# Graph layer on one core: the messages' half of z made transposed in PSUM

**Profile.** The page is one execution under the profiler, slowest core; times in us unless marked ns, Lnnn a source line. Parts: engine busy times, 40 slices in busy tenths (PEclk is TensorE's granted clock), DMA queues, the critical chain, the costliest instruction groups (busy, mean ns, idle before and its releaser), DMA issues.

```text
span 1950.2 us, 46969 instructions
## 1 busy us (share of the span) xinstructions
PE 1797.9 (92%) x12157; PEld 1637.4 (84%) x12353; DVE 1532.6 (79%) x2537; ACT 695.7 (36%) x911; POOL 1438.1 (74%) x1529
## 2 busy tenths in 40 slices
PE   8699999999999999998999999999999999988998
PEld 6598888888888888888888888888888888888887
DVE  7567877878788887787878887887787887876886
ACT  4433333333333333333333333333333333333332
POOL 6667777777777777777777777777777777777771
PEclk8799999999999999999999999999999999999999
DMA  9567677677766776766776767777767677676773
GB/s 308 150 155 176 172 181 179 171 181 180 183 177 175 182 179 173 181 181 171 189 180 176 181 177 176 184 178 181 180 172 182 180 179 185 172 180 166 177 182 81
DMA packets 165957, 346.61 MB, mean 178 GB/s; under 512 B 41366, under 2 KB 92244, under 8 KB 165684
## 3 DMA queue, kind: packets, MB, share of 16 engines
q0 software_dynamic: 72208, 196.57, 40.3%
q1 hardware_dynamic: 86004, 143.02, 28.1%
q10 hardware_dynamic: 7472, 3.94, 0.9%
HBM read 327.38 MB, written 16.00 MB: 176 GB/s over the span
## 4 chain that ended last, share of the span: by engine, by line
PE 36%; SPq 26%; DMA 17%; issue 10%; DVE 6%; ACTq 3%; ACT 1%; DVEq 0%
DMA lhs<-in_dst_rows 16%; SPq L879 15%; PE zp L1258 13%; PE mp L1283 7%; PE sum_p L1297 6%; SPq L869 4%; PE mp L1275 4%; SPq L901 2%; SPq L898 2%; DVE msgs L1138 2%; SPq L896 2%; ACTq L879 2%; DVE acts L1128 2%; ACTq L869 1%; PE sum_p L1301 1%
## 5 line engine op out<-in xcount | busy, mean ns | idle before, releaser
L968 POOL DMA_INDIRECT gath<-src_table,idx x837 | 792.6, 947 | 260.0 <-issue 246.5
L968 POOL DMA_INDIRECT xs<-src_table,idx x646 | 611.7, 947 | 205.6 <-issue 190.3
L1258 PE MATMUL zp<-rhs,lhs 128*128 128x256 f32 x3126 | 745.5, 382 | 0.0
L1258 PEld LDWEIGHTS zp<-rhs,lhs 128*128 128x128 f32 x3126 | 569.8, 192 | 62.7
L1021 ACT COPY aT<-mp 128x512 f32<-128x512 f32 x391 | 228.7, 585 | 1050.4 <-PE mp L1275 1003.0
L1283 PE MATMUL mp<-w_square,aT 128*128 128x128 f32 x3126 | 417.8, 277 | 44.8 <-ACT aT L1021 31.5
L1032 ACT ACTIVATE sig<-zp 128x1024 f32<-128x1024 f32 x391 | 400.0, 1023 | 141.6 <-DVE zp L1115 82.2
L1283 PEld LDWEIGHTS mp<-w_square,aT 128*128 128x128 f32 x3126 | 417.9, 194 | 10.3
L1297 PE MATMUL sum_p<-hot,msgs 128*128 128x64 f32 x3126 | 394.3, 269 | 1.1 <-DVE msgs L1138 1.0
L1297 PEld LDWEIGHTS sum_p<-hot,msgs 128*128 128x128 f32 x3126 | 382.4, 192 | 3.1 <-DVE msgs L1138 1.7
L1090 DVE TENSOR_SCALAR_CACHE_REDUCE lhs<-lhs,own_node 64x1024 f32<-64x1024 uint16 x196 | 250.6, 1279 | 110.9 <-DMA lhs<-in_dst_rows 98.6
(11 more groups left out here) (107 smaller groups left out, 562.1 us busy)
## 6 DMA issues: line engine op xcount, KB each, us to landing
lhs<-in_dst_rows SPq DMA_DIRECT2D x196, 256.0 KB
lhs<-in_e_ch SPq DMA_DIRECT2D x196, 256.0 KB
direct<-src_table ACTq DMA_DIRECT2D x3072, 1.0 KB
direct<-src_table SPq DMA_DIRECT2D x3072, 1.0 KB
gath<-src_table,idx POOLq DMA_INDIRECT x837
rhs<-dst_table SPq DMA_DIRECT2D x196, 64.0 KB
xs<-src_table,idx POOLq DMA_INDIRECT x646
src_table<-sums SPq DMA_DIRECT2D x12, 512.0 KB
```

The costliest lines, as they stand in the source:

```text
L968: return pool.indirect_dma_start(out=to, out_offset=None, in_=table[:, :], in_offset=bass.IndirectOffsetOnAxis(ap=index, axis=0))
L1258: last = nc.tensor.matmul(zp[b][:, i * 2 * D:(i + 1) * 2 * D], lhs[c % 2][:, t * P:(t + 1) * P], rhs[c % 2][:, :], start=(i % 2 == 0 and n ...
```

**Timings so far.**

- time, median of 3: 1951.18 us (1949.47 to 1952.08)
- time of the profiled execution: 1952.04 us
- its span: 1950.2 us
- PE busy: 1797.9 us, 92%
- DVE busy: 1532.6 us, 79%
- POOL busy: 1438.1 us, 74%
- ACT busy: 695.7 us, 36%
- gathers of the sources' table (L968): 837 + 646, mean 947 ns
- z_add (L1115, 128x1024): mean 1197 ns
- copy of the transposed (L1021): 391 of 585 ns
- mean granted TensorE clock: 0.984

**Computes.**

```python
h = relu(layernorm(x))                                   # 6250 x 128
msg_in = concat([h[src], h[dst], e], axis=-1)            # 200000 x (128 + 128 + 64), sorted by dst
messages = silu(msg_in @ w1 + b1) @ w2 + b2
messages = messages * sigmoid(msg_in @ wg + bg)
agg = segment_sum(messages, dst, 6250) / max(degree, 1)
out = x + silu(concat([h, agg], axis=-1) @ wu + bu)
```

**Patch.** z's two parts now lie in different banks of a z buffer: the messages' part, transposed (features on partitions, 512 edges along the bank), and the gates' part as before. For the messages' part TensorE transposes the gathered rows themselves into the bank and adds to them one product, `rhs` as the weights and four tiles of `lhs` moving. `z_add` then adds the gates' columns alone, and `a_mul` writes straight what the product with w2 reads: the four transposes of the activations and ScalarE's copy are gone. The gates' products come first, so `z_add` can run beside the rest. A ring slot is given back at the sigmoid of its half, not at `z_add`. TensorE's order in an iteration becomes w2 products, z of p + 2, messages of p; VectorE's becomes z_add, window, gate, a_mul, then the one-hot operands. The raw halves' products are split likewise, and those of the first two come before the branch. The branch tests for the usual program first.

```diff
             pe.wait_ge(edge_w_in, W_EDGE)
+            pe.wait_ge(staged_dst, DST_EARLY)
+            for p in range(2):
+                pe.wait_ge(raw_hT_done, p + 1)
+                raw_products(p)
+
+        def raw_products(p):
+
+            z = zp[p % 2]
+            nc.tensor.matmul(z[:, 0:HALF * P], w_node[:, 0:D], raw_hT[p], start=True, stop=False, skip_group_check=True)
+            for i in range(HALF):
+                nc.tensor.matmul(z[:, HALF * P + i * D:HALF * P + (i + 1) * D], raw_hT[p][:, i * P:(i + 1) * P],
+                                 w_node[:, D:2 * D], start=(i == 0), stop=False, skip_group_check=True)
 
...
-            with eng.If(general_case > 0):
+            with eng.If(general_case < 1):
+                windowed()
+            with eng.Else():
                 general()
-            with eng.Else():
...
-                eng.wait_ge(z_sum, summed(2 * direct_chunk(j - 2) + 1))
+                eng.wait_ge(sig_done, 2 * direct_chunk(j - 2) + 2)
...
-                        pool.wait_ge(z_sum, summed(2 * (c - RING) + h))
+                        pool.wait_ge(sig_done, 2 * (c - RING) + h + 1)
...
-                    def transposed(p):
-                        w = len(half_tiles(p)) * P
-                        act.wait_ge(tr_done, p + 1)
-                        if p >= 2:
-                            act.wait_ge(w2_done, p - 1)
-                        nc.scalar.copy(act_T[p % 2][:, 0:w], mp[p % 2][:, 0:w]).then_inc(aT_done, 1)
-
                     def sigmoids(p):
-                        w = len(half_tiles(p)) * 2 * D
-                        if raw(p):
-                            act.wait_ge(z_done, p + 1)
-                        else:
+                        act.wait_ge(z_done, p + 1)
+                        if not raw(p):
                             act.wait_ge(z_sum, summed(p))
                         if p >= 2:
                             act.wait_ge(msg_done, p - 1)
-                            act.wait_ge(a_done, p - 1)
-                        nc.scalar.activation(flat(sig[p % 2])[:, 0:w], zp[p % 2][:, 0:w], ACT.Sigmoid) \
-                            .then_inc(sig_done, 1)
-
...
-                        if p > 0:
-                            transposed(p - 1)
-                        some_rows(p, True)
                         sigmoids(p)
...
                     def z_add(p):
+
                         c, h = half_of(p)
                         tiles = gathered_tiles(p)
                         n = len(tiles)
-                        dve.wait_ge(z_done, p + 1)
+                        dve.wait_ge(gates_done, p + 1)
                         dve.wait_ge(gathered[2 * (c % RING) + h], rows_gathered(p))
-                        z = zp[p % 2][:, :].rearrange("p (t c) -> p t c", t=HALF)
+                        z = zp[p % 2][:, HALF * P:].rearrange("p (t c) -> p t c", t=HALF)
                         last = nc.vector.tensor_tensor(z[:, 0:n, :], z[:, 0:n, :],
-                                                       gath[c % RING][:, tiles[0]:tiles[0] + n, :], ALU.add)
+                                                       gath[c % RING][:, tiles[0]:tiles[0] + n, D:2 * D], ALU.add)
                         if fetched_by_row(p):
                             j = DIRECT_OF[c]
                             dve.wait_ge(direct_in[j % 8], 16 * P * (j // 8 + 1))
-                            last = nc.vector.tensor_tensor(z[:, n, :], z[:, n, :], direct[j % 2][:, :], ALU.add)
+                            last = nc.vector.tensor_tensor(z[:, n, :], z[:, n, :], direct[j % 2][:, D:2 * D], ALU.add)
                         last.then_inc(z_sum, 1)
 
                     def a_mul(p):
-                        b, n = p % 2, len(half_tiles(p))
+                        b, w = p % 2, len(half_tiles(p)) * P
                         dve.wait_ge(sig_done, p + 1)
                         if p >= 2:
-                            dve.wait_ge(tr_done, p - 1)
-                        nc.vector.tensor_tensor(act_in[b][:, 0:n, :],
-                                                zp[b][:, :].rearrange("p (t c) -> p t c", t=HALF)[:, 0:n, 0:D],
-                                                sig[b][:, 0:n, 0:D], ALU.mult).then_inc(a_done, 1)
+                            dve.wait_ge(w2_done, p - 1)
+                        nc.vector.tensor_tensor(act_T[b][:, 0:w], zp[b][:, 0:w], flat(sig[b])[:, 0:w], ALU.mult) \
+                            .then_inc(aT_done, 1)
 
                     def gate(p):
-                        b, n = p % 2, len(half_tiles(p))
+                        b, w = p % 2, len(half_tiles(p)) * D
                         dve.wait_ge(w2_done, p + 1)
-                        dve.wait_ge(sig_done, p + 1)
                         if p >= 2:
                             dve.wait_ge(added, p - 1)
-                        nc.vector.tensor_tensor(msg[b][:, 0:n, :],
-                                                mp[b][:, :].rearrange("p (t c) -> p t c", t=HALF)[:, 0:n, :],
-                                                sig[b][:, 0:n, D:2 * D], ALU.mult).then_inc(msg_done, 1)
+                        nc.vector.tensor_tensor(flat(msg[b])[:, 0:w], mp[b][:, 0:w],
+                                                flat(sig[b])[:, HALF * P:HALF * P + w], ALU.mult).then_inc(msg_done, 1)
 
...
                         if not raw(p):
                             z_add(p)
-                        if h == 0:
-                            if c + 1 < CHUNKS:
-                                hot_rows(c + 1)
-                        else:
-                            if c + 1 < CHUNKS:
-                                hot_cols(c + 1)
-                            if p - 1 in DST_AT:
-                                pair_to_stage(dve, DST_AT[p - 1])
-                            if p - 1 in UPDATE_AT:
-                                update_sum(dve, UPDATE_AT[p - 1])
+                        if h == 1 and c > 0:
+                            dve.wait_ge(added, halves_through(c - 1))
                             if c - 1 in SETTLED:
                                 shares(dve, SETTLED[c - 1])
-                            if c > 0:
-                                add_window(c - 1, bases_[(c - 1) % BASES])
-                        if 0 < p < HALVES - 2:
+                            add_window(c - 1, bases_[(c - 1) % BASES])
+                        if p > 0:
                             gate(p - 1)
                         a_mul(p)
-                        if h == 1 and c + 1 < CHUNKS:
-                            counts(c + 1)
+                        if p - 1 in DST_AT:
+                            pair_to_stage(dve, DST_AT[p - 1])
+                        if p - 1 in UPDATE_AT:
+                            update_sum(dve, UPDATE_AT[p - 1])
+                        if c + 1 < CHUNKS:
+                            if h == 0:
+                                hot_rows(c + 1)
+                            else:
+                                hot_cols(c + 1)
+                                counts(c + 1)
                         if p - 2 in UPDATE_AT:
                             update_out(dve, UPDATE_AT[p - 2])
...
                     def z_products(p):
-                        (c, h), b = half_of(p), p % 2
+
+
+                        (c, h), b, tiles = half_of(p), p % 2, half_tiles(p)
+                        k, n, z = c % 2, len(tiles), zp[b]
                         if raw(p):
-                            pe.wait_ge(raw_hT_done, p + 1)
-                            for i in range(HALF):
-                                nc.tensor.matmul(zp[b][:, i * 2 * D:(i + 1) * 2 * D], raw_hT[p][:, i * P:(i + 1) * P],
-                                                 w_node[:, 0:2 * D], start=(i % 2 == 0), stop=False,
-                                                 skip_group_check=True)
+                            if p >= 2:
+                                pe.wait_ge(raw_hT_done, p + 1)
+                                raw_products(p)
                         if p % 2 == 0:
-                            pe.wait_ge(lhs_in[c % 2], 32 * (c // 2 + 1))
+                            pe.wait_ge(lhs_in[k], 32 * (c // 2 + 1))
                             pe.wait_ge(hotT_done, c + 1)
-                        for i, t in enumerate(half_tiles(p)):
-                            last = nc.tensor.matmul(zp[b][:, i * 2 * D:(i + 1) * 2 * D], lhs[c % 2][:, t * P:(t + 1) * P],
-                                                    rhs[c % 2][:, :], start=(i % 2 == 0 and not raw(p)), stop=True,
-                                                    skip_group_check=True)
-                        last.then_inc(z_done, 1)
-
-                    def transposes(p):
-                        b = p % 2
-                        pe.wait_ge(a_done, p + 1)
+                        for i, t in enumerate(tiles):
+                            last = nc.tensor.matmul(z[:, HALF * P + i * D:HALF * P + (i + 1) * D],
```

(68 more changed lines are left out.)

**Forecast.** GpSimd's gathers were taken to set the end: last start 1908.4 us, landing 1914.3, about 15.4 more to 1930, unevenness to 1932, and about 1 us over the span: 1933 us, range 1928 to 1944.

**Effect.** New time over old: 0.9928, so faster.

The changed kernel takes 1935.56 us, the median of 20 runs, against 1952.38 us before (20 runs): a ratio of 0.9928, 95% interval 0.9911 to 0.9946, so 16.8 us less. The runs fall in groups: eleven from 1933.35 to 1935.72 us, eight from 1940.28 to 1945.49, one at 1957.88. The profiled execution took 1940.28 us with a span of 1938.5 and belongs to the second group, so its trace shows 11.7 us of gain against the span before, not the typical 16.8.

A forecast was written before the change was run, and what follows sets the result against it.

The forecast's parts named there:

- The cap: GpSimd's unchanged gather pace, 1.25 us apiece, caps the loop's gain: last gather lands at 1914.3 us, the end about 15.4 later.
- GpSimd's 4.95 us for the raw halves: GpSimd's one long wait, for z products of the raw halves before the gathers go on: its 4.95 us go.
- the z products: Raw halves lose their transposes, two raw products move ahead of the branch: z products GpSimd waited for come some 6 us earlier.
- TensorE's work: z and transposes on TensorE: the change swaps about as much as it saves, 2.19 us after against 2.17 before.
- The step that failed: TensorE's loop runs near 4.4 us a half instead of 4.75, catches the gathers long before the end, then waits for data.
- its slower side: TensorE's new order costs more than 4.85 us a half and falls behind the gathers: about 1975 us; slower has chance 0.07.
- A shorter chain between engines: Waiting goes in TensorE's loop: a copy, half of z_add, one hop between engines; 4.75 us a half falls to near 4.4.

**Why the prediction was right, and where it was not.**

**The main cause.** Two limits lie close together, and the change moved the kernel from the one nearly to the other. Before, the end was set by the work behind the gathers: TensorE, VectorE and the loads that SyncE issues for them. Its last z_add stood 15.6 us behind the landing of the last gather, and when the last gather came 6.1 us sooner, with only the start of the change put in, the last z_add gained 2.1 us. The change lets this work end sooner, and the time falls by 16.8 us (1952.4 to 1935.6). The gathers that GpSimd issues are the floor under it, at 1932 to 1935 us. With SyncE and ScalarE freed of the row by row fetches the changed kernel stayed at 1934.1 us (four runs, 1931.8 to 1934.9): its z_add, which needs the gathered rows, had reached the gathers before a third of the halves was done, and 52% of the chain that ended last was GpSimd's. The kernel before, freed in the same way, fell to 1937.7 us.

Eleven of the twenty runs of the changed kernel lie at that floor or less than 1 us above it (1933.4 to 1935.7 us). The profiled one, at 1940.3, does not: its last z_add is still 4.5 us behind the landing, and its chain is 26% SyncE's issuing, 20% the landing of `rhs` and 2% GpSimd's. That the gathers set the end of the faster runs is inferred from where they lie; none of them was traced.

With 188 of 1483 gathers left out the changed kernel took 1870.2 us, and the kernel before 1917.6. So the change is worth 47 us with fewer gathers, and about 17 here. That fall is not the floor alone, as the pace improved also where z_add stood more than 30 us behind the gathers (from 4.83 to 4.57 us a half of four tiles, halves 32 to 96): fewer gathers also shorten the waits for SyncE's loads.

**The cap, forecast as a last gather at 1908.4 us, its landing at 1914.3, and 15.4 us to the end.** Right in kind. In the traced execution the last gather starts at 1912.9: each took 949 ns instead of 946, and start to start 1.2551 us instead of 1.2517, which over 1482 of them is 5 us. With the row by row fetches left out the gathers went at the old pace, the last one started at 1906.7, and the whole took 1934.1. From the last z_add to the end are 15.2 us, forecast 15.4. The time was put 1 us over the span; it is 1.8 over it in both profiled executions.

**GpSimd's 4.95 us for the raw halves.** Forecast to go, and gone (0.3 us, no more than the gap it always has). The kernel before without the row by row fetches had the wait still, 4.4 us, and was 3.7 us slower than the changed one so edited. Half 8's z_add came 7.7 us sooner, where some 6 had been forecast for the z products. The start of the change alone, on the kernel before, gave only 2.2 us; the changed kernel with the start undone took 1942.1 us. In the traces 7.7 of the 11.5 us by which the last z_add comes sooner are the start's. But the runs of these two kernels spread by 12 and 25 us, so how the 16.8 us split between start and loop stays open.

**TensorE's work.** z and transposes were put at 2.19 us a half against 2.17. They measure 0.89 + 0.44 + 0.86 = 2.19. One page of the Trainium skill, "TensorE: Matmul & The Clock Gate", Part 4: PE-mode transpose, gives about 275 ns for a 128x128 transpose (bf16) in the context of one kernel, and says that its output goes to PSUM and so needs a copy by VectorE after it. The float32 transposes here take about as long (276 ns mean, started 0.11 us apart); the copy is not needed, since the next product is added to the transposed rows where they lie, and ScalarE's 391 copies of 585 ns are gone.

**The step that failed: "TensorE should then run near 4.4 us a half, catch up with the gathers long before the end, and wait for data."** It ran at 4.84 us from half 32 to 128 and at 4.77 from 128 to 368, came near the gathers only in the last few halves, and waited for gathered rows 0.3 us in all. The prediction had counted TensorE and GpSimd and left out SyncE, which has 26% of the chain on the page before. SyncE issues for about 8.6 us a chunk (two halves), as the first loads of two chunks in the kernel before show, which have no wait between them. That leaves a pair of halves of 4.4 us almost no room.

```profile
998.55 0.49 SPq L896 DMA_DIRECT2D lhs<-in_dst_rows  x1
...
1007.11 0.48 SPq L896 DMA_DIRECT2D lhs<-in_dst_rows  x1
```

In the changed kernel SyncE is nearly full, not quite: 76 times it waited for TensorE to free a buffer, 142.9 us in all. Its loads land late: TensorE waited 84.9 us for `rhs`, up to 3.6 at a time, VectorE 135.7 us for the destinations' rows. With the row by row fetches left out, and all gathers there, both waits were gone, TensorE ran at 4.38 us a half, and z_add had caught up by half 114. There the forecast of 4.4 is right, for a kernel whose SyncE is free. That edit relieves ScalarE's issuing too and takes the rows' traffic away; no run parts the three.

That the time came out as forecast is in part luck. The floor allows nothing much better than 1932 to 1934, and consumers that ran 0.4 us a half slower than forecast only just came near it: 4.84 us a half, kept up from half 32 on, is nearly the 4.85 that the prediction gave for its slower side.

**What was taken for the gain.** A shorter chain between engines was forecast as what speeds up TensorE. But with SyncE free the two kernels run at 4.42 and 4.38 us a half, nearly alike, in halves 32 to 96. They differ where fewer gathers are issued and SyncE fetches its rows: 4.66 us before against 4.56, on the mean of all halves. SyncE has the largest share of the chain beside TensorE there, 30% and 34%, and GpSimd none. That fits the one-hot operands no longer standing, with their wait for a DMA, in front of gate and a_mul. That this order and not another part of the loop's change does it is argued from the code; no run took it alone.

**What stays open.** With 188 gathers fewer TensorE's wait for `rhs` fell from 84.9 to 32.8 us, though the traffic fell only from 179 to 172 GB/s. Gathers and loads may be in each other's way on the DMA engines. Yet with all gathers there and the row by row fetches gone the wait was nothing, so late issuing has its part too. The Trainium skill, "DMA: Bandwidth & Descriptors", Queues, rings and completion order, says that each DMA engine takes packets in turn from the queues that have work, and that a semaphore is raised only after all earlier writes of that engine, across its queues. By that a load would be reported late when gathers are under way beside it. The trace agrees as far as it goes (16.5 us from issue to use for the 64 KB of `rhs` at 552 us, whose semaphore a load of 256 KB raises too); no run here separates it from other reasons.

Open is also what parts the groups of runs. The gathers' slower pace in the one trace of the changed kernel does not explain it by itself: with the start undone, a profiled execution of 1955.3 us had gathers of 946 ns.

**What to carry to other kernels.**

An engine whose busy share is 74% can have no time to spare: add its issue gaps (0.95 + 0.30 us a gather), multiply by the count, and compare with the span. Do so for every queue, SyncE's too, before the most busy engine is taken for the bound. And follow the distance between producer and consumer through the whole run: where a ring lies between them, a gain in the consumer pays until that distance is used up, here 15.6 us at the end, and what is left of it is seen only when the producer is made faster.

**What was not expected of the hardware.**

The pace of the gathers seems to belong to an execution, not to the kernel: minimum and median were 942 and 946 ns in the trace before and in that of the changed kernel without row by row fetches, 945 and 949 ns in that of the changed kernel, and the 32 early gathers from x, ahead of anything that was changed, moved with them (940/945 to 943/947). In the traces of the other edits the median was 946 or 947 ns, so this rests on one execution of eight. In a kernel bound by 1483 gathers it is 5 us. And a load of 64 KB, for which TensorE waited 64 times in 196 chunks, was in one case usable only 16.5 us after its issue, while gathers, single rows and larger loads were under way beside it.
